# Last edge pass of a graph network: the finished rows go to DRAM in order, and are scattered to the result in the following stage

## The chip, the cores and the metric

The kernel runs on one core of one Trainium2 chip. The core has five engines that run side by side: TensorE (matmuls; PE in the profile, with its weight loads PEld), VectorE (DVE), ScalarE (ACT), GpSimd (POOL) and SyncE (SP, which here only issues transfers). Each works through its own instructions in order and waits on semaphores. Transfers between DRAM and the on-chip memory SBUF are moved by 16 DMA engines. The metric is device time in microseconds.

## The reference

x has 50,000 nodes of 256 numbers. There are 25,000 edges, sorted by destination. The reference is, cut to what matters:

```python
# graph part: three layers, each  h = x @ W ; out = sum over edges and self loops of h[src]*norm ; + b ; gelu after the first two
x = x + gnn(layernorm(x), edges, W1, b1, W2, b2, W3, b3)
# routed feed-forward: the rows of the highest weights alone are processed
z = layernorm(x)
weights = z @ wr + br
idx = top_k(weights, 25000)[:24999]
x = x + z + scatter(idx, (gelu(z[idx] @ w1 + b1) @ w2 + b2) * weights[idx])
```

Here z + x stands for the row itself plus its layer norm: with r = 1/sqrt(variance + eps) and m the mean, x + z = x * (1 + r) - m * r. Rows that are not chosen end as this.

## The kernel before, in words

After a short look at the order of the edges the kernel has four parts, one after the other. All engines join at the end of each.

1. The **node pass** (to some 1350 us) computes all three layers for every node as if it had no edge. Most nodes have none, so it also writes x * (1 + r) - m * r for every row to the result.
2. The **edge passes**, layers 0, 1 and 2 (from some 1350, 1800 and 2170 us), correct the nodes that have edges. The edges stand in ET = 196 tiles of 128. One visit of a loop handles one tile in each of several stages, and each stage runs a fixed number of visits (its lag) behind the first. In layer 2 GpSimd gathers the source rows (`fetch`, L967, into `msg`); VectorE adds the carry from the tile before (`carry`, L1110); TensorE sums rows of one destination (L1015); VectorE adds the node's own row (`add_own`, L1125); TensorE transposes (L1025) and multiplies by the weights (L1039, L389 to L391), with ScalarE (L1057) and VectorE (L1133) splitting the operand into a high and a low part. VectorE then adds the residual `xe` into `x2` (L1143), takes statistics (`bn_stats` L1147, `bn_aggr` L1151) and the dot product with `wr` (`route`, L1174). For each four tiles VectorE adds eps (L1158), GpSimd takes the power -1/2 (L999) and VectorE makes shift and scale (L1166, L1168). ScalarE finishes the row (`finish_tile`, L1072), and GpSimd scatters it to the result (`put`, L980), with rows that are not the last of their destination dropped by a bound on the index.
3. The **selection** (from 2853 us) finds the threshold of the highest weights on VectorE by bisection, and writes lists of the chosen rows. GpSimd prepares a table `meta` of four numbers for each row.
4. The **expert stage** (from 3097 us) gathers the chosen rows from the result, runs the feed-forward network on them and scatters them back.

In layer 2 the lags are: VectorE carry 0, add_own 1, low part 2, residual 4, statistics 5, aggregate 6, eps and route 7, scales 10; ScalarE high part 1, finish 14; GpSimd put 16. In what follows, visit i of an engine is the pass of its loop in which the stage of lag 0 has tile i. SyncE's program for layer 2 is, for each tile i in order, the load of `own` (L935) and then that of `xe` (L946). Both go into rings of four, so each waits for its buffer:

```python
def load_own(layer):
    def stage(v):
        at_least(sp, tot_done, total(layer, v) - RING + 1)   # add_own of tile i-4 is done
        ...
def load_x(v):
    alone(sp, x2e_done, v.n - RING + 1)                      # residual of tile i-4 is done
    ...
```

In the selection GpSimd's last three lines are these (L1325 to L1327). `c_meta` reaches 2 with VectorE's reciprocal (L1469), which stands after the bisection and after the loops that make the lists:

```python
pool.wait_ge(c_meta, 2)
g.tensor_tensor(meta[:, :, :, 1], rs3[:, :, :], rec3[:, :, :], ALU.mult)
g.tensor_tensor(meta[:, :, :, 3], shift3[:, :, :], rec3[:, :, :], ALU.mult).then_inc(c_meta, 1)
```

SyncE waits in the selection for this last `c_meta` and then stores `meta` to DRAM (L1282).

Of the kernel before, what the change touches and what calls it, by code (L numbers as in the profile page):

```python
# [12 lines left out]
P = 128  # L13
RING = 4
# [54 lines left out]
def gnn_ffn(nc, x, src, dst, W1, b1, W2, b2, W3, b3, wr, br, w1, fb1, w2, fb2, out):  # L69
# [21 lines left out]
    with ExitStack() as ctx:  # L91
# [15 lines left out]
        def dram(name, shape, dt=F32):  # L107
            return nc.dram_tensor(name, shape, dt, kind="Internal").ap()
# [4 lines left out]
        rows = [dram(f"rows{l}", (ROWS if l else EXT, D)) for l in range(3)]  # L113
        x_dst = dram("x_dst", (ET * P, D))
        turned_dst = dram("turned_dst", (ET, P))
        last_at = dram("last_at", (EXT, 1))
# [741 lines left out]
        with phase() as block:  # L858
# [21 lines left out]
        x2 = ring("x2", [P, U, D])  # L880
        stats3 = ring("stats3", [P, RING, 6])
        mv3 = ring("mv3", [P, U, 2])
        veps3 = ring("veps3", [P, ET])
# [3 lines left out]
        (e_pro, e_ready, same_done, carry_done, sum_done, tot_done, et_done, eh_done, el_done, pz_done, eo_done, x2e_done,  # L887
         st3_done, mv3_done, eps3_done, pow3_done, sc3_done, dot3_done, fin3_done) = (sem(k) for k in (
            "e_pro", "e_ready", "same_done", "carry_done", "sum_done", "tot_done", "et_done", "eh_done", "el_done",
            "pz_done", "eo_done", "x2e_done", "st3_done", "mv3_done", "eps3_done", "pow3_done", "sc3_done", "dot3_done",  # L890
            "fin3_done"))
# [4 lines left out]
        ext3 = [None] + [r[EXT:ROWS, :].rearrange("(t p) d -> t p d", p=P) for r in rows[1:]]  # L896
        x_dst3 = x_dst.rearrange("(t p) d -> t p d", p=P)
        same_flat = same[:, :, :].rearrange("p t e -> p (t e)")
# [25 lines left out]
        with phase() as block:  # L924
            @block.sync
            def _(sp):
# [17 lines left out]
                def load_x(v):  # L944
                    alone(sp, x2e_done, v.n - RING + 1)
                    sp.dma_start(xe[:, v.at(RING), :], x_dst3[v.n]).then_inc(XE_LD[v.at(RING)], 16)  # L946

                for layer in range(2):
                    for s in range(RING):
                        at_least(sp, E_ST[s], 16 * layer * ROUNDS)  # L950
                    stages = [(load_own(layer) if layer else load_row, 0), (store_tile(layer), 6)]
                    plain(0, WARM4, ET, stages, RING)
                    turning(sp, WARM4, ET, stages, RING)
                    plain(ET, ET + 6, ET, stages, RING)
                for s in range(RING):
                    sp.wait_ge(E_ST[s], 32 * ROUNDS)
                last_visit(sp, [(load_own(2), 0), (load_x, 0)], 0)

            @block.gpsimd
            def _(pool):  # L960
# [14 lines left out]

                def put(t):

                    at_least(pool, OUT_ST[t % RING], 16 * (t // RING))
                    pool.wait_ge(fin3_done, t + 1)
                    g.indirect_dma_start(out=out, out_offset=bass.IndirectOffsetOnAxis(ap=emit_i[:, t:t + 1], axis=0),  # L980
                                         in_=x2[:, t % U, :], in_offset=None, bounds_check=N - 1,
                                         oob_is_err=False).then_inc(OUT_ST[t % RING], 16)

                for t in range(ET):
# [6 lines left out]
                for s in range(RING):  # L991
                    pool.wait_ge(E_ST[s], 32 * ROUNDS)
                for t in range(ET + 16):
                    if t < ET:
                        fetch(2, t)
                    q = (t - 11) // 4
                    if t >= 11 and t % 4 == 3 and q < ET // 4:
                        pool.wait_ge(eps3_done, q + 1)
                        g.tensor_tensor(rs_e[:, q * 4:q * 4 + 4], veps3[:, q * 4:q * 4 + 4], minus_half[:, 0:4],  # L999
                                        ALU.pow).then_inc(pow3_done, 1)  # L1000
                    if t >= 16:
                        put(t - 16)
                for s in range(RING):
                    pool.wait_ge(OUT_ST[s], 16 * ROUNDS)

# [43 lines left out]
            def _(act):  # L1049
# [11 lines left out]
                def gelu_tile(layer):  # L1061
# [4 lines left out]
                    return stage  # L1066

                def finish_tile(v):

                    act.wait_ge(dot3_done, v.n + 1)  # L1070
                    alone(act, sc3_done, v.turn(4) + 1)
                    nc.scalar.activation(x2[:, v.at(U), :], x2[:, v.at(U), :], ACT.Identity, bias=shift_e[:, bass.ds(v.n, 1)],  # L1072
                                         scale=one_e[:, bass.ds(v.n, 1)]).then_inc(fin3_done, 1)

                visits(act, lambda layer: [(high_tile(layer), 1), (gelu_tile(layer), 2)], 2)
                last_visit(act, [(high_tile(2), 1), (finish_tile, 14)], 14)

            @block.vector
            def _(dve):
# [58 lines left out]
                def residual_tile(v):  # L1138
                    dve.wait_ge(XE_LD[v.at(RING)], 16 * (v.turn(RING) + 1))
                    if not isinstance(v.n, int) or v.n >= U:  # L1140
                        dve.wait_ge(OUT_ST[v.at(RING)], 16 * (v.turn(RING) - U // RING + 1))
                    dve.wait_ge(pz_done, total(2, v) + 1)
                    v_.tensor_tensor(x2[:, v.at(U), :], pZ[v.at(2)][:, 0:D], xe[:, v.at(RING), :], ALU.add).then_inc(x2e_done, 1)  # L1143

                def statistics(v):
                    dve.wait_ge(x2e_done, v.n + 1)
                    v_.bn_stats(stats3[:, v.at(RING), :], x2[:, v.at(U), :]).then_inc(st3_done, 1)  # L1147

                def aggregate(v):
                    alone(dve, st3_done, v.n + 1)  # L1150
                    v_.bn_aggr(mv3[:, v.at(U), :], stats3[:, v.at(RING), :]).then_inc(mv3_done, 1)  # L1151

                def add_eps(v):

                    if v.at(4) == 3:
                        dve.wait_ge(mv3_done, v.n + 1)
                        first = v.at(U) - 3
                        v_.tensor_scalar(veps3[:, bass.ds(v.n - 3, 4)], mv3[:, first:first + 4, 1], EPS, None,  # L1158
                                         ALU.add).then_inc(eps3_done, 1)

                def scales(v):

                    if v.at(4) == 3:
                        first = v.at(U) - 3
                        dve.wait_ge(pow3_done, v.turn(4) + 1)
                        v_.scalar_tensor_tensor(out=shift_e[:, bass.ds(v.n - 3, 4)], in0=mv3[:, first:first + 4, 0], scalar=-1.0,  # L1166
                                                in1=rs_e[:, bass.ds(v.n - 3, 4)], op0=ALU.mult, op1=ALU.mult)
                        v_.tensor_scalar(one_e[:, bass.ds(v.n - 3, 4)], rs_e[:, bass.ds(v.n - 3, 4)], 1.0, None,  # L1168
                                         ALU.add).then_inc(sc3_done, 1)

                def route(v):
                    dve.wait_ge(mv3_done, v.n + 1)
                    at_least(dve, dot3_done, v.n - 1)
                    v_.scalar_tensor_tensor(out=junk3[:, v.at(2), :], in0=x2[:, v.at(U), :], scalar=mv3[:, v.at(U), 0:1],  # L1174
                                            in1=wr_row[:, :], op0=ALU.subtract, op1=ALU.mult,
                                            accum_out=dot_e[:, bass.ds(v.n, 1)]).then_inc(dot3_done, 1)
# [9 lines left out]
        with phase() as block:  # L1186
# [53 lines left out]
        tallies_i = sb("tallies_i", [P, 2], I32)  # L1240

        f1_in = sb("f1_in", [P, KC, H])
        f1_hi = sb("f1_hi", [P, KC, H], F32R)
# [24 lines left out]
            "f_got", "f_split", "c_step", "c_cnt", "c_tot", "c_bits", "c_ready", "c_take", "c_spill", "c_spill_st",  # L1268
            "c_spread", "c_lift", "c_iota", "c_w", "c_meta", "c_meta_st"))
        NUMBER_DIGITS = -(-N.bit_length() // 2)  # L1270

        with phase() as block:
            @block.sync
            def _(sp):
                sp.dma_start(f1_in[:, :, :], w1.rearrange("(k p) n -> p k n", p=P)).then_inc(f_got, 16)
                sp.dma_start(f2_in[:, :, :], w2.rearrange("(k p) n -> p k n", p=P)).then_inc(f_got, 16)
                with nc.allow_non_contiguous_dma(reason="a bias to columns"):
                    sp.dma_start(fb1_col[:, :], fb1.rearrange("(k p) -> p k", p=P)).then_inc(f_got, 16)
                sp.dma_start(fb2_row[:, :], fb2.rearrange("(o n) -> o n", o=1).to_broadcast([P, D])).then_inc(f_got, 16)
                sp.wait_ge(c_w, 1)  # L1280
                sp.wait_ge(c_meta, 3)
# [24 lines left out]
            def _(pool):  # L1306
# [461 lines left out]
```

## Time and profile before

| | |
|---|---|
| time before, median of 3 runs | 4548.15 us (4543.95 to 4549.99) |
| the profiled execution: its time | 4551.85 us |
| the profiled execution: span from first to last instruction | 4549.6 us |
| granted TensorE clock, mean over the span | 0.91 |
| busy: PE, DVE, ACT, POOL | 80%, 62%, 45%, 60% |
| bytes moved by DMA | 632.50 MB, mean 139 GB/s |

Times inside the profile are counted from the start of the span. "Idle before, releaser" after a row is how long the engine stood still just before it and what ended that. A granted clock of 1.00 is TensorE at 2.4 GHz throughout, 0.50 is 1.2 GHz throughout.

### The profile page before, as it was taken

To read this page: it belongs to the slowest core of one execution; us is meant where nothing else is said; L and a number is where in the kernel's file an instruction comes from. 1 tells how busy PE (TensorE), PEld (TensorE's weight loads), DVE (VectorE), ACT (ScalarE), POOL (GpSimd) and SP (SyncE) were. 2 spreads that over 40 slices of the span, in tenths; PEclk is the share of its full clock that TensorE was granted. 3 is DMA by queue.
4 is the path that set the end of the run, shared out by engine and by line. 5 is a ranking of instruction groups with operands and counts; after the bars stand their busy time and mean duration, and the time that the engine had idled before them with its cause. 6 is when DMAs were issued, how large, how long until landed. Compare 5 with 4: busy or idle time off the path is not lost. (4 is left out here: it accounts for less than half of the span.)

```text
span 4549.6 us, 89772 instructions
## 1 busy us (share of the span) xinstructions
PE 3646.9 (80%) x24452; PEld 3314.1 (73%) x24452; DVE 2822.5 (62%) x8601; ACT 2067.8 (45%) x3939; POOL 2714.4 (60%) x2804
## 2 busy tenths in 40 slices
PE   5998999999976676899766665005999998999997
PEld 4998999999965565788555554005888888888887
DVE  4888888888865565677667666564444444444443
ACT  2776777777753333444222222003444444444443
POOL 5884777877877777555576666004444444444444
PEclk8999999999989999999888887557999999999999
DMA  6997888986646667788444454001111111111110
GB/s 107 202 220 244 300 288 285 302 265 213 211 138 183 184 184 184 216 243 252 137 139 143 146 151 136 22 0 39 38 37 39 39 37 41 38 37 39 38 27 14
DMA packets 449859, 632.50 MB, mean 139 GB/s; under 512 B 94371, under 2 KB 274234, under 8 KB 449374
## 3 DMA queue, kind: packets, MB, share of 16 engines
q1 hardware_dynamic: 342386, 429.13, 31.2%
q0 software_dynamic: 102736, 199.29, 16.4%
q8 instruction: 154, 2.52, 0.2%
q14 instruction: 183, 1.50, 0.1%
q10 hardware_dynamic: 4400, 0.05, 0.1%
HBM read 302.90 MB, written 337.60 MB: 141 GB/s over the span
## 5 line engine op out<-in xcount | busy, mean ns | idle before, releaser
L1015 PE MATMUL bank<-msg,same 128*128 128x256 f32 x1176 | 419.9, 442 | 386.6 <-DVE msg L1110 346.9
L1711 DVE TENSOR_TENSOR hid_lo<-hid,hid_hi 128x512 fp32r<-128x512 f32 x416 | 287.8, 692 | 710.1 <-ACT hid_hi L1672 710.1
L389 PE MATMUL bank<-w_hi,xt_hi 128*128 128x256 f32 x2352 | 658.2, 280 | 0.0
L391 PE MATMUL bank<-w_hi,xt_lo 128*128 128x256 f32 x2352 | 657.6, 280 | 0.0
L390 PE MATMUL bank<-w_lo,xt_hi 128*128 128x256 f32 x2352 | 654.9, 278 | 0.0
L1057 ACT ACTIVATE et_hi<-bank 128x256 fp32r<-128x256 f32 x588 | 225.7, 384 | 808.8 <-PE bank L1025 808.8
L1110 DVE SCALAR_TENSOR_TENSOR msg<-bank,carry_by,msg 128x256 f32<-128x256 f32 x585 | 282.7, 483 | 462.4 <-DMA msg<-rows,got_src 220.8
L1668 ACT ACTIVATE hid<-bank,fb_col 128x512 f32<-128x512 f32 x416 | 285.9, 687 | 586.9 <-PE bank L1609 586.9
L1015 PEld LDWEIGHTS bank<-msg,same 128*128 128x128 f32 x1176 | 199.1, 211 | 450.4 <-issue 421.4
L967 POOL DMA_INDIRECT msg<-rows,got_src x392 | 381.2, 973 | 211.0 <-PE bank L1015 140.4
L740 DVE TENSOR_TENSOR xt_lo<-bank,xt_hi 128x512 fp32r<-128x512 f32 x588 | 400.1, 680 | 168.7 <-ACT xt_hi L631 168.2
L1623 PE MATMUL bank<-f_hi,hid_hi 128*128 128x256 f32 x1664 | 495.3, 298 | 0.0
L1625 PE MATMUL bank<-f_hi,hid_lo 128*128 128x256 f32 x1664 | 488.9, 294 | 0.0
L1626 PE MATMUL bank<-f_lo,hid_hi 128*128 128x256 f32 x1664 | 488.0, 293 | 0.0
L1567 POOL DMA_INDIRECT out_dram<-y,put_i x208 | 214.2, 1030 | 457.2 <-DVE y L1723 424.8
L390 PEld LDWEIGHTS bank<-w_lo,xt_hi 128*128 128x128 f32 x2352 | 447.2, 190 | 31.4
L389 PEld LDWEIGHTS bank<-w_hi,xt_hi 128*128 128x128 f32 x2352 | 448.8, 191 | 0.0
L391 PEld LDWEIGHTS bank<-w_hi,xt_lo 128*128 128x128 f32 x2352 | 446.0, 190 | 0.0
L631 ACT ACTIVATE xt_hi<-bank 128x512 fp32r<-128x512 f32 x588 | 343.9, 588 | 83.5 <-PE bank L583 82.6
L1623 PEld LDWEIGHTS bank<-f_hi,hid_hi 128*128 128x128 f32 x1664 | 339.4, 204 | 15.7
L390 PE MATMUL bank<-w_lo,et_hi 128*128 128x256 f32 x1176 | 350.8, 298 | 0.0
L391 PE MATMUL bank<-w_hi,et_lo 128*128 128x256 f32 x1176 | 349.5, 297 | 0.0
(281 smaller groups left out, 10973.3 us busy)
## 6 DMA issues: line engine op xcount, KB each, us to landing
rows<-hid SPq DMA_DIRECT2D x392, 256.0 KB
rows<-n SPq DMA_DIRECT2D x196, 256.0 KB
rows<-eo SPq DMA_DIRECT2D x392, 128.0 KB
own<-rows SPq DMA_DIRECT2D x392, 128.0 KB
xin<-in_x_dram SPq DMA_DIRECT2D x195, 256.0 KB, 3.2
out_dram<-xin SPq DMA_DIRECT2D x195, 256.0 KB, 4.0
x_dst<-xd SPq DMA_DIRECT2D x98, 256.0 KB, 4.6
xe<-x_dst SPq DMA_DIRECT2D x196, 128.0 KB, 2.1
```

Of the source, the lines that this page charges most:

```text
L389: nc.tensor.matmul(out_ps, hi(k), whi(k), start=False, stop=False, skip_group_check=True)
L390: nc.tensor.matmul(out_ps, hi(k), wlo(k), start=False, stop=False, skip_group_check=True)
L391: last = nc.tensor.matmul(out_ps, lo(k), whi(k), start=False, stop=(k == KC - 1), skip_group_check=True)
L631: nc.scalar.activation(xt_hi[:, l, v.at(2), :, :].rearrange("p k c -> p (k c)"), pT[l][:, :], ACT.Copy).then_inc(xh_done[l], 1)
L740: v_.tensor_tensor(xt_lo[:, l, v.at(2), :, :].rearrange("p k c -> p (k c)"), pT[l][:, :], xt_hi[:, l, v.at(2), :, :].rearrange("p k c -> p ...
L967: g.indirect_dma_start(out=msg[:, t % RING, :], out_offset=None, in_=rows[layer], in_offset=bass.IndirectOffsetOnAxis(ap=ids, axis=0)).the ...
L1015: t_.matmul(pS[v.at(2)][:, 0:D], same[:, v.n, :], msg[:, v.at(RING), :], start=True, stop=True).then_inc(sum_done, 1)
L1623: t_.matmul(y_ps, hid_hi[:, s, rr], f2_hi[:, f, :], start=(f == 0 and r % 2 == 0), stop=False, skip_group_check=True)
L1625: t_.matmul(y_ps, hid_lo[:, s, rr], f2_hi[:, f, :], start=False, stop=False, skip_group_check=True)
L1626: last = t_.matmul(y_ps, hid_hi[:, s, rr], f2_lo[:, f, :], start=False, stop=last_f, skip_group_check=True)
L1668: nc.scalar.activation(hid[:, f % 2, :], pA[f % 2][:, :], ACT.Gelu_apprx_tanh, bias=fb1_col[:, f:f + 1]).then_inc(act_done, 1)
L1711: v_.tensor_tensor(hid_lo[:, f % 4, :], hid[:, f % 2, :], hid_hi[:, f % 4, :].bitcast(F32), ALU.subtract).then_inc(hl_done, 1)
```

## The change

In layer 2 the finished row no longer goes from GpSimd to the result. SyncE stores it in order of the edges to a new DRAM tensor `edge_out`, as a third step of its visit behind the two loads (lag 22), and GpSimd's `put` is taken out. In the selection SyncE loads the 196 tiles back into a ring `xo` of 14, and GpSimd scatters them to the result, behind its three lines of `meta`. VectorE's two statistics operations are taken out: the residual add becomes a `scalar_tensor_tensor` that also gives the row sum, each four tiles' row sums become minus the mean, and ScalarE squares the row with this as bias and sums up (lag 8). The lags of route, eps, scales, power, and finish grow.

```diff
+        edge_out = dram("edge_out", (ET * P, D))
...
+                def store_edge(v):
+                    sp.wait_ge(fin3_done, v.n + 1)
+                    sp.dma_start(edge_out3[v.n], x2[:, v.at(U), :]).then_inc(OUT_ST[v.at(RING)], 16)
...
-                last_visit(sp, [(load_own(2), 0), (load_x, 0)], 0)
+                last_visit(sp, [(load_own(2), 0), (load_x, 0), (store_edge, 22)], 22)
+                for s in range(RING):
+                    sp.wait_ge(OUT_ST[s], 16 * ROUNDS)
...
-                def put(t):
-
-                    at_least(pool, OUT_ST[t % RING], 16 * (t // RING))
-                    pool.wait_ge(fin3_done, t + 1)
-                    g.indirect_dma_start(out=out, out_offset=bass.IndirectOffsetOnAxis(ap=emit_i[:, t:t + 1], axis=0),
-                                         in_=x2[:, t % U, :], in_offset=None, bounds_check=N - 1,
-                                         oob_is_err=False).then_inc(OUT_ST[t % RING], 16)
...
-                for t in range(ET + 16):
+                for t in range(ET + 18):
                     if t < ET:
                         fetch(2, t)
-                    q = (t - 11) // 4
-                    if t >= 11 and t % 4 == 3 and q < ET // 4:
+                    q = (t - 17) // 4
+                    if t >= 17 and t % 4 == 1 and q < ET // 4:
                         pool.wait_ge(eps3_done, q + 1)
...
-                    if t >= 16:
-                        put(t - 16)
-                for s in range(RING):
-                    pool.wait_ge(OUT_ST[s], 16 * ROUNDS)
...
+                def spread_tile(v):
+
+                    alone(act, sq3_done, v.n - 1)
+                    alone(act, mean3_done, v.turn(4) + 1)
+                    nc.scalar.activation(junk_a[:, v.at(2), :], x2[:, v.at(U), :], ACT.Square,
+                                         bias=minus_mean[:, bass.ds(v.n, 1)],
+                                         accum_out=square_e[:, bass.ds(v.n, 1)]).then_inc(sq3_done, 1)
...
-                last_visit(act, [(high_tile(2), 1), (finish_tile, 14)], 14)
+                last_visit(act, [(high_tile(2), 1), (spread_tile, 8), (finish_tile, 19)], 19)
...
-                    v_.tensor_tensor(x2[:, v.at(U), :], pZ[v.at(2)][:, 0:D], xe[:, v.at(RING), :], ALU.add).then_inc(x2e_done, 1)
-
-                def statistics(v):
-                    dve.wait_ge(x2e_done, v.n + 1)
-                    v_.bn_stats(stats3[:, v.at(RING), :], x2[:, v.at(U), :]).then_inc(st3_done, 1)
-
-                def aggregate(v):
-                    alone(dve, st3_done, v.n + 1)
-                    v_.bn_aggr(mv3[:, v.at(U), :], stats3[:, v.at(RING), :]).then_inc(mv3_done, 1)
+                    v_.scalar_tensor_tensor(out=x2[:, v.at(U), :], in0=pZ[v.at(2)][:, 0:D], scalar=1.0,
+                                            in1=xe[:, v.at(RING), :], op0=ALU.mult, op1=ALU.add,
+                                            accum_out=sum_e[:, bass.ds(v.n, 1)]).then_inc(x2e_done, 1)
+
+                def mean(v):
+
+                    if v.at(4) == 3:
+                        dve.wait_ge(x2e_done, v.n + 1)
+                        v_.tensor_scalar(minus_mean[:, bass.ds(v.n - 3, 4)], sum_e[:, bass.ds(v.n - 3, 4)], -1.0 / D, None,
+                                         ALU.mult).then_inc(mean3_done, 1)
...
-                last_visit(dve, [(carry(2), 0), (add_own(2), 1), (low_tile(2), 2), (residual_tile, 4), (statistics, 5),
-                                 (aggregate, 6), (add_eps, 7), (route, 7), (scales, 10)], 10)
+                last_visit(dve, [(carry(2), 0), (add_own(2), 1), (low_tile(2), 2), (residual_tile, 4), (mean, 5), (route, 9),
+                                 (add_eps, 10), (scales, 15)], 15)
...
+        XO = 14
+        xo = sb("xo", [P, XO, D])
...
+                for t in range(ET):
+                    at_least(sp, XO_ST[t % XO], 16 * (t // XO))
+                    sp.dma_start(xo[:, t % XO, :], edge_out3[t]).then_inc(XO_LD[t % XO], 16)
                 sp.wait_ge(c_w, 1)
                 sp.wait_ge(c_meta, 3)
...
                 g.tensor_tensor(meta[:, :, :, 3], shift3[:, :, :], rec3[:, :, :], ALU.mult).then_inc(c_meta, 1)
+
+                for t in range(ET):
+                    pool.wait_ge(XO_LD[t % XO], 16 * (t // XO + 1))
+                    g.indirect_dma_start(out=out, out_offset=bass.IndirectOffsetOnAxis(ap=emit_i[:, t:t + 1], axis=0),
+                                         in_=xo[:, t % XO, :], in_offset=None, bounds_check=N - 1,
+                                         oob_is_err=False).then_inc(XO_ST[t % XO], 16)
+                for s in range(XO):
+                    pool.wait_ge(XO_ST[s], 16 * (ET // XO))
```

## Rows read from the trace of the kernel before

**Rows 1.** Busy time by stretch: layer 0, then layer 2; PEclk, DMA share, GB/s last.

```profile
1600.00:1700.00 100.00, 69.70 (x436) 58.88 (x434) 58.71 (x159) 30.44 (x80) 75.63 (x81) 0.98 0.70 186
2500.00:2600.00 100.00, 65.71 (x326) 54.27 (x324) 70.01 (x257) 26.87 (x60) 67.32 (x66) 0.83 0.48 146
```

**Rows 2.** Groups by line, 2360 to 2700 us, layer 2.

```profile
L980 POOL DMA_INDIRECT out_dram<-x,emit_i x99 | 101.3, 1023 | 49.1 <-issue 27.9 <-ACT x L1072 21.2
...
L967 POOL DMA_INDIRECT msg<-rows,got_src x100 | 100.4, 1004 | 30.5 <-issue 23.5 <-PE bank L1015 6.7 <-ACT x L1072 0.3
...
L1072 ACT ACTIVATE x<-x,shift_e,one_e 128x256 f32<-128x256 f32 x100 | 60.1, 601 | 0.0
...
L1057 ACT ACTIVATE et_hi<-bank 128x256 fp32r<-128x256 f32 x100 | 38.4, 384 | 250.9 <-PE bank L1025 250.9
...
L999 POOL TENSOR_TENSOR rs_e<-veps,minus_half 128x4 f32<-128x4 f32 x25 | 30.0, 1199 | 28.9 <-DVE veps L1158 28.9
...
L1168 DVE TENSOR_SCALAR one_e<-rs_e x25 | 4.8, 191 | 0.0
```

**Rows 3.** Timeline, VectorE: the first and the last of layer 2's 195 carries.

```profile
2177.70 0.48 DVE L1110 SCALAR_TENSOR_TENSOR msg<-bank,carry_by,msg 128x256 f32<-128x256 f32 x1 [10.46 <-DMA msg<-rows,got_src]
...
2820.75 0.48 DVE L1110 SCALAR_TENSOR_TENSOR msg<-bank,carry_by,msg 128x256 f32<-128x256 f32 x1 [1.46 <-DMA msg<-rows,got_src]
```

**Rows 4.** Timeline, VectorE, two visits of layer 2 before its first put.

```profile
2192.87 0.48 DVE L1110 SCALAR_TENSOR_TENSOR msg<-bank,carry_by,msg 128x256 f32<-128x256 f32 x1
2193.27 0.47 DVE L1125 SCALAR_TENSOR_TENSOR tot<-own,own_by,bank 128x256 f32<-128x256 f32 x1
...
2193.99 0.41 DVE L1143 TENSOR_TENSOR x<-bank,xe 128x256 f32<-128x256 f32 x1
2194.32 0.41 DVE L1147 BATCH_NORM_STATS2 stats<-x 128x6 f32<-128x256 f32 x1
...
2194.74 0.45 DVE L1174 SCALAR_TENSOR_TENSOR junk<-x,mv,wr_row 128x256 f32<-128x256 f32 x1
2195.12 0.08 DVE L1174 DVE_READ_ACCUMULATOR junk<-x,mv,wr_row 128x1 f32 x1
2195.12 0.48 DVE L1110 SCALAR_TENSOR_TENSOR msg<-bank,carry_by,msg 128x256 f32<-128x256 f32 x1
...
2198.01 0.48 DVE L1125 SCALAR_TENSOR_TENSOR tot<-own,own_by,bank 128x256 f32<-128x256 f32 x1 [0.17 <-DMA own<-rows]
```

**Rows 5.** Timeline, layer 2: a residual and SyncE's two issues behind it.

```profile
2508.20 0.41 DVE L1143 TENSOR_TENSOR x<-bank,xe 128x256 f32<-128x256 f32 x1
...
2508.83 0.33 SPq L946 DMA_DIRECT2D xe<-x_dst  x1
...
2509.43 0.33 SPq L935 DMA_DIRECT2D own<-rows  x1
```

**Rows 6.** Loads of xe: 2360 to 2700 us; then 2185 to 2190 us.

```profile
DMA to landing us min/median/max: 1.9/2.1/2.8
...
DMA to landing us min/median/max: 2.4/3.0/3.7
```

**Rows 7.** Timeline, end of the selection and start of the expert stage.

```profile
3079.58 5.49 POOL L1326 TENSOR_TENSOR meta<-rs,rec 128x588 f32<-128x588 f32 x1 [218.03 <-DVE rec L1469]
...
3085.03 3.49 POOL L1327 TENSOR_TENSOR meta<-shift,rec 128x588 f32<-128x588 f32 x1
...
3096.56 1.28 ACT L1651 ACT_TABLE_LOAD   x1 [230.54 <-PEq L1272]
```

**Rows 8.** Timeline, GpSimd: first and last of seven puts back to back.

```profile
2837.57 0.98 POOL L980 DMA_INDIRECT out_dram<-x,emit_i  x1 [0.30 <-DMA out_dram<-x,emit_i]
...
2845.29 0.98 POOL L980 DMA_INDIRECT out_dram<-x,emit_i  x1 [0.30 <-issue]
```

**Rows 9.** Timeline, TensorE: two row sums of layer 2, at 1.2 GHz.

```profile
2501.13 1.05 PE L1015 MATMUL bank<-msg,same 128*128 128x256 f32 x2
...
2503.90 0.69 PE L1015 MATMUL bank<-msg,same 128*128 128x256 f32 x2
```

More of the change, by code:

```diff
@@ L880, in gnn_ffn @@
         x2 = ring("x2", [P, U, D])
-        stats3 = ring("stats3", [P, RING, 6])
-        mv3 = ring("mv3", [P, U, 2])
+        sum_e = ring("sum_e", [P, ET])
+        minus_mean = ring("minus_mean", [P, ET])
+        square_e = ring("square_e", [P, ET])
+        junk_a = ring("junk_a", [P, 2, D])
         veps3 = ring("veps3", [P, ET])
@@ L887, in gnn_ffn @@
         (e_pro, e_ready, same_done, carry_done, sum_done, tot_done, et_done, eh_done, el_done, pz_done, eo_done, x2e_done,
-         st3_done, mv3_done, eps3_done, pow3_done, sc3_done, dot3_done, fin3_done) = (sem(k) for k in (
+         mean3_done, sq3_done, eps3_done, pow3_done, sc3_done, dot3_done, fin3_done) = (sem(k) for k in (
             "e_pro", "e_ready", "same_done", "carry_done", "sum_done", "tot_done", "et_done", "eh_done", "el_done",
-            "pz_done", "eo_done", "x2e_done", "st3_done", "mv3_done", "eps3_done", "pow3_done", "sc3_done", "dot3_done",
+            "pz_done", "eo_done", "x2e_done", "mean3_done", "sq3_done", "eps3_done", "pow3_done", "sc3_done", "dot3_done",
             "fin3_done"))
@@ L896, in gnn_ffn @@
         ext3 = [None] + [r[EXT:ROWS, :].rearrange("(t p) d -> t p d", p=P) for r in rows[1:]]
-        x_dst3 = x_dst.rearrange("(t p) d -> t p d", p=P)
+        x_dst3, edge_out3 = (a.rearrange("(t p) d -> t p d", p=P) for a in (x_dst, edge_out))
         same_flat = same[:, :, :].rearrange("p t e -> p (t e)")
@@ L1153, in add_eps @@
+                def mean(v):
[3 more added lines that the diff above has]
+                                         ALU.mult).then_inc(mean3_done, 1)
                 def add_eps(v):
                     if v.at(4) == 3:
[L1156 to L1159, printed above, removed]
+                        dve.wait_ge(sq3_done, v.n + 1)
+                        v_.tensor_scalar(veps3[:, bass.ds(v.n - 3, 4)], square_e[:, bass.ds(v.n - 3, 4)], 1.0 / D, EPS,
+                                         ALU.mult, ALU.add).then_inc(eps3_done, 1)
@@ L1161, in scales @@
                 def scales(v):
                     if v.at(4) == 3:
-                        first = v.at(U) - 3
                         dve.wait_ge(pow3_done, v.turn(4) + 1)
-                        v_.scalar_tensor_tensor(out=shift_e[:, bass.ds(v.n - 3, 4)], in0=mv3[:, first:first + 4, 0], scalar=-1.0,
-                                                in1=rs_e[:, bass.ds(v.n - 3, 4)], op0=ALU.mult, op1=ALU.mult)
+                        v_.tensor_tensor(shift_e[:, bass.ds(v.n - 3, 4)], minus_mean[:, bass.ds(v.n - 3, 4)],
+                                         rs_e[:, bass.ds(v.n - 3, 4)], ALU.mult)
@@ L1171, in route @@
                 def route(v):
-                    dve.wait_ge(mv3_done, v.n + 1)
                     at_least(dve, dot3_done, v.n - 1)
-                    v_.scalar_tensor_tensor(out=junk3[:, v.at(2), :], in0=x2[:, v.at(U), :], scalar=mv3[:, v.at(U), 0:1],
-                                            in1=wr_row[:, :], op0=ALU.subtract, op1=ALU.mult,
+                    alone(dve, mean3_done, v.turn(4) + 1)
+                    v_.scalar_tensor_tensor(out=junk3[:, v.at(2), :], in0=x2[:, v.at(U), :],
+                                            scalar=minus_mean[:, bass.ds(v.n, 1)],
+                                            in1=wr_row[:, :], op0=ALU.add, op1=ALU.mult,
                                             accum_out=dot_e[:, bass.ds(v.n, 1)]).then_inc(dot3_done, 1)
@@ L1269, in gnn_ffn @@
             "c_spread", "c_lift", "c_iota", "c_w", "c_meta", "c_meta_st"))
+        XO_LD, XO_ST = sems("xo_ld", XO), sems("xo_st", XO)
         NUMBER_DIGITS = -(-N.bit_length() // 2)
```

## The prediction, made before the changed kernel was run

> **What bounds the kernel now.** I read the busy time by stretch first, because the change touches two stages and each has its own limit. In layer 2 no engine is full: TensorE 66%, VectorE 70%, GpSimd 67% [rows 1]. The groups of that stretch say who sets the pace. Take GpSimd's work for four tiles, with the idle time ahead of each instruction: four gathers of 1.004 us and 0.305 idle (30.5 over 100), four puts of 1.023 and 0.496, one power of 1.199 and 1.156. That is 5.24 + 6.08 + 2.36 = 13.67 us, or 3.42 us a tile [rows 2]; 100 tiles in 340 us are 3.4. So GpSimd's list of instructions is the loop, and its idle time is waiting for the others inside it. Over the whole layer VectorE's carries run from 2177.70 to 2820.75, and 194 steps make that 3.315 us a tile [rows 3]; it is a little less than 3.4 because the first puts start 16 tiles late.
>
> The second place is the end of the selection. GpSimd stands idle there for 218.03 us, until VectorE's reciprocal at L1469 [rows 7]. That looks like free room for a scatter. But the row names what ends the idle time, and this wait stands ahead of the new scatter in GpSimd's program: engines run in order, so the scatter starts behind it. The reader should see the two end times: GpSimd's last instruction of the stage ends at 3085.03 + 3.49 = 3088.52, and the next stage begins at 3096.56. Only 8 us are left to hide in.
>
> **The scatter in its new place.** There are 196 puts. Where puts follow each other alone, six steps take 2845.29 - 2837.57 = 7.72 us, 1.287 each [rows 8]. From 3088.8 the last of 196 is issued 195 x 1.287 = 251.0 us later, and a landing (taken like a load's, 2.5 us, between 2.1 and 3.0 [rows 6]) ends it at 3342.3. Against 3096.3 that is 246 us more. Bounds: 1.28 us (0.98 and 0.30 of wait, [rows 8]) to 1.33 (1.023 in the midst of layer 2 and 0.305 as between its gathers, [rows 2]) a put, 244 to 254. The loads from edge_out don't add to it: a slot of xo is in use for a landing, a load (3.0 at most in the median [rows 6]) and SyncE's issue, under 7 us, and comes round after 14 x 1.287 = 18 us. SyncE's store of meta is queued behind the load of the last tile, which waits for put 181; it goes out some 18 us before the last put, which covers it. Nothing on GpSimd stands behind the scatter in this stage, but all engines wait for its end.
>
> **Layer 2 without the puts.** GpSimd has four gathers and a power left: 4 x 1.31 + 1.4 = 6.6 us for four tiles, 1.66 a tile, so the pace passes to another. The trace has a stretch that shows it: before the first put VectorE runs visits with no gap, carry to carry 2192.87 to 2195.12, 2.25 us [rows 4]. From that the change takes statistics and aggregate, 2194.74 - 2194.32 = 0.42. It adds an accumulator's read (0.08 in the route [rows 4]), and one small operation more for four tiles; eps, mean, shift and scale at up to 0.19 each [rows 2] are at most 0.19 a tile, of which that visit held none. VectorE's floor is so 1.91 to 2.10 us, and I take 2.03.
>
> A longer loop stands beside it. SyncE works through own, xe, store in one list. Its load of xe waits for the residual of visit i, and the load of own for the next tile is queued behind it, although its own buffer has long been free; add_own needs this two visits on. Before, that loop has slack at 3.3 us a tile; at 2.25 it already bites, 0.17 us of waiting for own [rows 4]. Its length, step by step: from add_own's start to the residual's 2193.99 - 2193.27 = 0.72 [rows 4]; the residual with its sum about 0.50 (0.41 before, 0.46 for the route with its read); 0.22 from its end to SyncE's issue of xe, and 0.60 from issue to issue [rows 5]. The new store stands between, with one more 0.60, and it is here that SyncE's added work costs. Its wait for the finished row is met early, since finish runs three visits ahead of it. Sum: 0.72 + 0.50 + 0.22 + 0.60 + 0.60 = 2.64, and then own's landing L, for two visits. A load lands in 2.1 us in this layer and in 3.0 where the loads crowd [rows 6], which gives 2.37 and 2.82 us a tile. As more bytes will move in each us, I take 2.5 between them: (2.64 + 2.5) / 2 = 2.57 us a tile.
>
> The gain is then 194 x (3.315 - 2.57) = 144.5 us. At the end of the layer 16 puts of 1.287 [rows 8] vanish, 21 us, and eight squares and five finishes of 0.6 [rows 2] come in, 8 us, each partly beside other work: between 13 us less and 8 more, and I take 0.
>
> **The rest.** ScalarE's square costs nothing on the path: with 0.384 for the high part and 0.601 each for finish and square (like the finish, a square reads one number per row as bias), and 0 to 0.6 for reading the accumulator, ScalarE has 1.6 to 2.2 us of work a tile, and now idles 2.5 us a tile [rows 2]; without that cover it would set the pace at 2.2. The power moves to six tiles later with its eps, so that GpSimd no longer waits 1.156 us for it [rows 2]; off the path either way.
>
> TensorE: at 1.2 GHz it needs 2503.90 - 2501.13 = 2.77 us from row sum to row sum [rows 9], more than 2.57. But layer 0, with about 2.5 us a tile (two gathers each, 81 in 100 us) and TensorE 70% busy, was granted 0.98 [rows 1], nearly all at 2.4 GHz. I count no loss.
>
> **Sum.** 246 - 144.5 = 101.5 us longer. Against the profiled execution's own time, 4551.85 us (2.25 us around the span), this is 4653; that execution was 3.7 us above the median shown, so 4649 us.
>
> **Rivals.** With T us a tile the change in time is 246 - 194 x (3.315 - T), and it turns at T = 2.05.
>
> *Not slower:* loads of own land so early that SyncE's loop never binds, and VectorE's floor decides, at T = 1.91 to 2.05: 27 us faster to even, 4521 to 4548. It needs L of 1.5 or less; 1.9 is the shortest seen [rows 6]. Short of that, at T from 2.05 to 2.37, it is even to 63 us slower.
>
> *TensorE at 1.2 GHz:* T = 2.77 to 3.05 with some waiting, 140 to 195 us slower. For it: layer 2 was granted 0.83 [rows 1]; against it, layer 0.
>
> *The DMA engines are the limit, so that moving the put to SyncE changes no pace:* T stays 3.315 and the scatter is all loss, 246 us, 4794. Against it: 0.48 of the engines' time at 146 GB/s in layer 2, with 0.70 at 186 GB/s in layer 0 [rows 1]; at T = 2.57 four transfers of 128 KB a tile are 204 GB/s. The Trainium skill, DMA: Bandwidth & Descriptors, "Issuing engines are not separate DMA queues", speaks for this rival: transfers of every issuing engine share the same 16 DMA engines, and another issuer saves only sequencer time. By that rule the store would cost the engines what the put did, and only GpSimd's 1.3 us would be saved; the trace agrees that the engines are shared, but it is just GpSimd's sequence that set the pace.
>
> *Square needs another table than the high part and the finish:* two loads of 1.28 us [rows 7] a tile make ScalarE's 1.59 + 2.57 = 4.15 us the pace: 246 + 162 = 408 us slower, 4956. Against it: copy and identity share a table now, and the groups of layer 2 hold no load. The Trainium skill, ScalarE: Activation LUTs, "Table sets: the hidden batching unit", states that a change of set costs a load and that cheap functions stand in every set as filler; it doesn't name square among them, so it leaves this open.
>
> **Chances.** SyncE's loop at 2.37 to 2.82 (4607 to 4695): 70%. T between 2.05 and 2.37: 10%. Not slower: 5%. Clock: 8%. DMA engines: 4%. Tables: 2%. Something else: 1%. From 4580 to 4725 lie the first, two thirds of the second and most of the clock's: 83%. About 0.2% (9 us) is what a measurement of this kernel can tell from no change. Of the rival that isn't slower I give 2% to faster and 3% to the same.
>
> **What would show it.** Right: layer 2's carries 2.4 to 2.8 us apart, VectorE waiting for own ahead of add_own; GpSimd idle some 218 us in the selection and then 196 puts 1.29 us apart, the expert stage some 250 us after the lists are ready; the expert stage as long as before. Wrong: puts issued during the bisection, carries under 2.1 us apart, a residual that waits for the store of edge_out, or puts that wait for the loads of xo.

## The result, and the profile after

The changed kernel takes 4678.35 us (median of 4 runs, 4667.09 to 4680.97) against 4549.07 us of the kernel before, timed beside it: 1.0272 times as long, 95% interval 1.0258 to 1.0287. The profiled execution took 4680.97 us, with a span of 4679.2 us and a granted clock of 0.91.

Where the 129.6 us between the two spans lie follows from five instants that both traces have: layer 2's first and last carry, VectorE's first instruction of the selection, the table load that opens the expert stage, and the end.

| stretch | before | after | difference |
|---|---|---|---|
| start to layer 2's first carry | 2177.70 | 2185.21 | +7.5 |
| first to last carry, 194 steps | 643.05 (3.315 a tile) | 522.40 (2.693) | -120.7 |
| last carry to the selection | 32.86 | 23.16 | -9.7 |
| selection to the expert stage | 242.95 | 494.78 | +251.8 |
| expert stage | 1453.0 | 1453.6 | +0.6 |

The first row has nothing of the change in it. Over the 14 traces of this study, whose programs are alike up to there, that instant lies between 2172.6 and 2187.1 us. So 7.5 of the 28 us by which the spans differ more than forecast (129.6 against 101.5) are scatter between runs.

First the selection, against [rows 7]. The timeline shows GpSimd's wait, the two products, the first and the last put, SyncE's store of `meta`, and the expert stage's first instruction:

```profile
2956.39 5.49 POOL L1337 TENSOR_TENSOR meta<-rs,rec 128x588 f32<-128x588 f32 x1 [217.68 <-DVE rec L1488]
2961.83 3.48 POOL L1338 TENSOR_TENSOR meta<-shift,rec 128x588 f32<-128x588 f32 x1
2965.49 1.12 POOL L1342 DMA_INDIRECT out_dram<-xo,emit_i  x1 [0.18 <-issue]
...
3199.94 0.37 SPq L1293 DMA_DIRECT2D meta_dram<-meta  x1
...
3214.79 0.97 POOL L1342 DMA_INDIRECT out_dram<-xo,emit_i  x1 [0.30 <-DMA out_dram<-xo,emit_i]
...
3225.55 1.28 ACT L1670 ACT_TABLE_LOAD   x1 [481.76 <-PEq L1280]
```

GpSimd is idle for the same 218 us as before, and then issues 196 puts (3214.79 - 2965.49) / 195 = 1.278 us apart. What follows the products took 8 us in [rows 7] and takes 260 here. Its last 10 us are not puts: L1280, where the engines join at the end of the stage, shows in the view by source line what GpSimd's sequencer does there (duration in ns, then the start; DRAIN stands at the join and, as e14 below shows, lasts past the engine's last work):

```profile
L1280 POOLq COMPARE_BRANCH  x1: 43/43/43, 3217.2 to 3217.2; - x1
L1280 POOLq DRAIN  x1: 7897/7897/7897, 3217.4 to 3217.4; - x1
```

The puts have landed by 3217.2, and GpSimd's drain then takes 7.90 us more, to 3225.3, before the other engines go on.

Layer 2, against [rows 1 to 5]: a stretch by windows (the last three numbers are granted clock, DMA share, GB/s), then groups, then waits (total, times, longest), all between 2300 and 2600 us:

```profile
2300.00:2500.00 200.00, 148.19 (x794) 106.50 (x793) 146.15 (x576) 100.20 (x289) 89.25 (x90) 0.94 0.65 190
```

```profile
L1130 DVE SCALAR_TENSOR_TENSOR tot<-own,own_by,bank 128x256 f32<-128x256 f32 x108 | 51.8, 480 | 74.6 <-DMA own<-rows 74.1
...
L1069 ACT ACTIVATE junk_a<-x,minus_mean 128x256 f32<-128x256 f32 x107 | 53.9, 503 | 1.8 <-DVE minus_mean L1156 0.5 <-issue 0.2
L1069 ACT ACTIVATION_READ_ACCUMULATOR junk_a<-x,minus_mean (+1 forms) x107 | 20.2, 189 | 0.0
...
L976 POOL DMA_INDIRECT msg<-rows,got_src x107 | 105.3, 984 | 155.0 <-PE bank L1012 150.3 <-issue 4.7
```

```profile
DVE tot L1130 <- DMA own<-rows: 74.1, 89, 3.1
...
SPq L61 <- DVE x L1148: 87.9, 90, 2.1
```

The wait has changed sides. GpSimd, which set the pace before, now stands idle for 155 of 300 us ahead of its gathers, and VectorE waits for `own` in 89 of 108 tiles. SyncE waits as often for VectorE's residual (L61 is the helper that waits ahead of the x load). Two engines that wait for each other are a circle, and the timeline shows its steps:

```profile
2440.14 0.42 DVE L1148 SCALAR_TENSOR_TENSOR x<-bank,xe 128x256 f32<-128x256 f32 x1
...
2440.78 0.33 SPq L949 DMA_DIRECT2D xe<-x_dst  x1
...
2441.37 0.35 SPq L953 DMA_DIRECT2D edge_out<-x  x1
...
2441.99 0.33 SPq L938 DMA_DIRECT2D own<-rows  x1
2442.28 0.48 DVE L1130 SCALAR_TENSOR_TENSOR tot<-own,own_by,bank 128x256 f32<-128x256 f32 x1 [0.92 <-DMA own<-rows]
...
2445.10 0.48 DVE L1130 SCALAR_TENSOR_TENSOR tot<-own,own_by,bank 128x256 f32<-128x256 f32 x1 [0.80 <-DMA own<-rows]
```

From the residual to the x load's issue 0.64 us, to the store 0.59, to the own load 0.62, and 3.11 from there to the add_own that waited for it (the second one; each own load is for the tile after next). Over the layer, 152 of the 196 add_own instructions waited for their load, and started 2.11 to 4.73 us after its issue, 2.89 in the mean.

### The profile page after: what moved, and what is told of

It reads as the page before. It is cut to its first block and busy times, and to the rows that moved or that the text cites. A ratio compares the mean times of both kernels' runs of the same rounds, so it can differ in the third digit from the quotient of the medians.

```text
span 4679.2 us, 90984 instructions
## 1 busy us (share of the span) xinstructions
PE 3606.6 (77%) x24452; PEld 3246.5 (69%) x24452; DVE 2762.8 (59%) x8454; ACT 2163.2 (46%) x4331; POOL 2690.3 (57%) x2804
## 5 line engine op out<-in xcount | busy, mean ns | idle before, releaser
L1012 PE MATMUL bank<-msg,same 128*128 128x256 f32 x1176 | 389.3, 414 | 212.6 <-DVE msg L1115 175.0
L1642 PE MATMUL bank<-f_hi,hid_hi 128*128 128x256 f32 x1664 | 495.2, 298 | 0.0
L1616 PE MATMUL bank<-ident,nx 128*128 128x128 f32 x424 | 86.1, 369 | 395.1 <-DVE nx L1715 395.1
L1012 PEld LDWEIGHTS bank<-msg,same 128*128 128x128 f32 x1176 | 184.9, 196 | 255.9 <-issue 224.6
L1616 PEld LDWEIGHTS bank<-ident,nx 128*128 128x128 f32 x424 | 66.6, 186 | 417.8 <-DVE nx L1715 417.8
L1130 DVE SCALAR_TENSOR_TENSOR tot<-own,own_by,bank 128x256 f32<-128x256 f32 x588 | 279.1, 475 | 121.4 <-DMA own<-rows 120.0
```

The costliest lines, as they stand in the source:

```text
L1012: t_.matmul(pS[v.at(2)][:, 0:D], same[:, v.n, :], msg[:, v.at(RING), :], start=True, stop=True).then_inc(sum_done, 1)
L1642: t_.matmul(y_ps, hid_hi[:, s, rr], f2_hi[:, f, :], start=(f == 0 and r % 2 == 0), stop=False, skip_group_check=True)
```

## The experiments

Twelve more kernels were run. "A tile" is first to last carry of layer 2 over 194; "selection" is VectorE's first instruction of it to the expert stage's table load. The last two were run once. Differences between runs are worked out from the ratios, at 4549 us, because not all ran on the same chip.

| run | us | ratio to before, 95% | a tile, us | selection, us |
|---|---|---|---|---|
| before | 4549 | 1 | 3.315 | 243.0 |
| changed | 4678.4 | 1.0272 (1.0258 to 1.0287) | 2.693 | 494.8 |
| e1_store_first | 4635.4 | 1.0183 (1.0164 to 1.0202) | 2.478 | 494.7 |
| e2_x_later | 4543.7 | 0.9982 (0.9972 to 0.9991) | 2.024 | 494.9 |
| e3_scatter_ahead | 4455.0 | 0.9786 (0.9769 to 0.9802) | 2.662 | 277.4 |
| e4_old_statistics | 4734.8 | 1.0399 (1.0381 to 1.0416) | 2.998 | 495.2 |
| e5_both_mended | 4319.5 | 0.9505 (0.9489 to 0.9521) | 2.016 | 276.5 |
| e8_old_statistics_late | 4671.8 | 1.0283 (1.0266 to 1.0300) | 2.708 | 494.8 |
| e9_old_statistics_x_later | 4594.7 | 1.0110 (1.0093 to 1.0127) | 2.334 | 494.7 |
| e10_statistics_alone | 4491.5 | 0.9886 (0.9870 to 0.9903) | 2.977 | 242.6 |
| e11_late_lags_alone | 4481.1 | 0.9853 (0.9837 to 0.9869) | 2.920 | 242.6 |
| e12_some_puts_early | 4304.2 | 0.9465 (0.9449 to 0.9481) | 2.030 | 249.6 |
| e13_half_the_puts | 4547.6 | | 2.662 | 369.8 |
| e14_filled_join | 4679.0 | | 2.681 | 497.9 |

**Is it SyncE's circle?** Two edits of one line, first the store taken out of the circle, then the circle cut (the notes behind # here and below are not part of the kernels):

```diff
-                last_visit(sp, [(load_own(2), 0), (load_x, 0), (store_edge, 22)], 22)
+                last_visit(sp, [(load_own(2), 0), (store_edge, 22), (load_x, 0)], 22)   # e1
+                last_visit(sp, [(load_own(2), 0), (load_x, 2), (store_edge, 24)], 24)   # e2
```

> SyncE's order in a visit of layer 2 becomes own load, store, x load, in place of own load, x load, store. The x load (which waits for VectorE's residual) and the own load of the next visit are then neighbours, and the store's 0.6 us leaves the circle add_own, residual, x load, own load, landing. Theory (the circle sets the 2.69 us a tile of layer 2): two tiles take 0.6 us less, so a tile 2.39 us, 194 x 0.3 = 58 us gone, about 4620 us. Rival (the pace is set by how much the transfers move, or by VectorE's or ScalarE's work): nothing moves on those, 4670 to 4685 us.

> SyncE starts the x load two visits later (and the store two later), so that the residual that it waits for is long done and the own loads no longer stand behind it. Theory (the circle sets the pace): the circle is gone and layer 2 goes at VectorE's work, 2.0 to 2.25 us a tile, so 85 to 135 us less than the changed kernel: 4545 to 4595 us. Rival (transfers' volume sets the pace at 2.69 us a tile): 4670 to 4685 us. Rival (GpSimd's two operations and its wait for the matmuls are next): 2.4 to 2.5 us a tile, 4620 to 4640 us.

e1 gains 40 of the 58 us expected; a tile takes 2.478 us. Its own loads take longer, 3.06 us from issue to the waiting add_own (132 of them) instead of 2.89. More bytes move in each us, 211 GB/s between 2300 and 2500 us against 190; that this is the reason is not shown. The longer landing gives back 0.17 of the store's 0.6 us in two tiles, and leaves (0.6 - 0.17) / 2 = 0.215 a tile, as measured. e2's rows between 2300 and 2600 us (waits; the windows' row is for 2300 to 2500) say that the circle is gone:

```profile
DVE tot L1130 <- DMA own<-rows: 2.4, 6, 0.8
...
SPq L61 <- DVE x L1148: 8.3, 33, 0.4
```

```profile
2300.00:2500.00 200.00, 175.88 (x1059) 142.47 (x1058) 189.31 (x773) 133.40 (x386) 128.55 (x121) 0.97 0.86 255
```

VectorE is 95% busy at 2.02 us a tile; e9 below shows that it sets this pace. The same transfers now run at 255 GB/s, so at 190 GB/s the DMA engines were not the limit. The Trainium skill, DMA: Bandwidth & Descriptors, "Issuing engines are not separate DMA queues", calls the sequencer time that another issuer saves usually small beside the transfer. Here it was not small for the loop: the puts' 1.3 us a tile off GpSimd's list, and SyncE's stores in their place, took a tile from 2.920 to 2.708 us (e11 and e8 below), where SyncE's circle stopped it.

**Is it the place of the scatter?** e3 moves the loop over the 196 puts up by three lines, ahead of the wait for the reciprocal (its new place is shown):

```diff
+                for t in range(ET):
+                    pool.wait_ge(XO_LD[t % XO], 16 * (t // XO + 1))
+                    g.indirect_dma_start(out=out, ...).then_inc(XO_ST[t % XO], 16)
                 pool.wait_ge(c_meta, 2)
                 g.tensor_tensor(meta[:, :, :, 1], rs3[:, :, :], rec3[:, :, :], ALU.mult)
```

> In the selection GpSimd's 196 puts stand ahead of its wait for VectorE's softmax, and not behind it. Theory (the puts cost only because they start at the end of a 218 us idle time of GpSimd): they run from about 2740 to 2991 us beside VectorE's selection, the two multiplies follow at about 3000 and the next stage starts near 3010 in place of 3225.6 us: 216 us less, about 4462 us. Rival (busy VectorE and GpSimd share something, and either's work stretches): puts of 1.6 us end near 3055, or the selection itself ends later, 4500 to 4530 us. Rival (the transfers of the rows back in are the bound, and not GpSimd's issue): each put waits for its row's landing, and the end moves by the same amount as the reads allow, over 4530 us.

The timeline of e3:

```profile
2735.41 1.12 POOL L1338 DMA_INDIRECT out_dram<-xo,emit_i  x1 [2.50 <-DMA xo<-edge_out]
...
2991.38 1.45 POOL L1342 TENSOR_TENSOR meta<-rs,rec 128x588 f32<-128x588 f32 x1
2992.77 1.44 POOL L1343 TENSOR_TENSOR meta<-shift,rec 128x588 f32<-128x588 f32 x1
3002.38 1.28 ACT L1670 ACT_TABLE_LOAD   x1 [264.50 <-PEq L1280]
```

The selection falls from 494.8 to 277.4 us, 217 less (216 expected). The puts take (2991.38 - 2735.41) / 196 = 1.306 us beside a busy VectorE, so nearly what they took behind the wait. With this one edit the changed kernel is 2.1% faster than the kernel before.

**What are the new statistics worth?** e4 keeps the store and the scatter, but goes back to the old statistics with the old lags. e8 is e4 with the lags of the changed kernel, and e9 is e8 with e2's line:

```diff
-                for t in range(ET + 16):        # e4; GpSimd's power in visit 4q + 11
-                    q = (t - 11) // 4
+                for t in range(ET + 18):        # e8; in visit 4q + 17
+                    q = (t - 17) // 4
...
-                                 (aggregate, 6), (add_eps, 7), (route, 7), (scales, 10)], 10)
+                                 (aggregate, 6), (route, 9), (add_eps, 10), (scales, 15)], 15)
```

> Only half of the change: the rows are stored in order by SyncE and scattered in the selection, but the edge tile's mean and variance come from VectorE's statistics instructions as in the kernel before (no Square on ScalarE, no sum with the residual). Theory (SyncE's circle binds layer 2 in the changed kernel, and VectorE's saving of about 0.42 us a tile lies beside it): VectorE's work of some 2.3 us a tile is still below 2.69, the time stays, 4665 to 4690 us. Rival (VectorE's work sets the pace): 194 x 0.42 = 81 us more, about 4760 us.

e4 came out between the two, at 4735 us, so neither held. Its GpSimd groups, from 2300 to 2600 us, name a third thing:

```profile
L974 POOL DMA_INDIRECT msg<-rows,got_src x99 | 96.0, 969 | 27.4 <-issue 27.4
L998 POOL TENSOR_TENSOR rs_e<-veps,minus_half 128x4 f32<-128x4 f32 x25 | 30.0, 1199 | 151.4 <-DVE veps L1153 151.4
```

GpSimd waits 6 us ahead of each power, and the next gathers stand behind it in order. With the old lags eps of four tiles comes in VectorE's visit 4q + 10, and the gather for visit 4q + 12 stands behind the power that waits for it. So there was a second circle, through eps, power, gather and carry. e8, which moves only the lags, bears this out.

> As the run with the old statistics, but with the lags of the changed kernel: eps at 10, GpSimd's power at 17, scales at 15, finish at 19. Theory (that run went at 3.00 us a tile because GpSimd, no longer held by the puts, ran into its wait for eps, and its gathers left late; VectorE's saved work was not what it lacked): the pace goes back to SyncE's circle, 2.69 us a tile, about 4675 us. Rival (VectorE's two statistics instructions, 0.42 us a tile, are what it lacked): stays at 4725 to 4740 us.

> The same as the run before (old statistics, late lags), with SyncE's x load two visits later. Theory (without SyncE's circle VectorE's work sets the pace, and the old statistics cost it 0.3 to 0.4 us a tile): 2.3 to 2.4 us a tile against 2.02, 58 to 75 us more than the run with the x load later alone: 4600 to 4620 us. Rival (another engine or the transfers stop it at 2.0 as well): about 4545 us.

With the late lags alone (e8) the wait for eps falls to 11.6 us and the time is the changed kernel's, 1.0283 against 1.0272. So under SyncE's circle the new statistics buy nothing, and the later lags buy 53 us. Without the circle (e9 against e2) the new statistics are worth 58 us: 2.334 against 2.024 us a tile, as VectorE is the limit there and waits for nothing of weight.

**The other half alone, and its lags alone.** e10 has the new statistics and lags with GpSimd's puts still in layer 2, at lag 21. e11 is the kernel before with nothing but the lags:

> The other half of the change alone: sums with the residual and Square on ScalarE with their lags, while GpSimd still scatters each tile to the result in layer 2 (at lag 21) and the selection is as before. Theory (in the kernel before GpSimd's list of gathers and puts set the pace, so work taken from VectorE buys nothing): 3.3 us a tile, five more visits of lag at the end, 4545 to 4565 us. GpSimd's wait for eps (28.9 us in 100 tiles before) may go with the later power: then up to 55 us less, 4495 us. Rival (VectorE's work counted): 80 us less, 4470 us.

> The kernel before with nothing but the later lags of the changed one in layer 2 (route 9, eps 10, scales 15, finish 19, GpSimd's power 17, put 21): statistics, scatter and selection as before. Theory (the half with the statistics gained 52 us because GpSimd no longer waits for eps ahead of its power, 1.16 us in four tiles, and not because VectorE has less to do): about the same 3.0 us a tile, 4490 to 4505 us. Rival (the shorter work of VectorE makes its products ready earlier): 3.3 us a tile, 4540 to 4560 us; both in part: between these.

The lags alone gain 1.5% (4481 us, some more than the 4490 to 4505 expected), the new statistics with them 1.1%. So the whole gain comes from the lags, as e11's rows for GpSimd, from 2360 to 2700 us, show beside [rows 2]:

```profile
L980 POOL DMA_INDIRECT out_dram<-x,emit_i x115 | 117.8, 1025 | 43.5 <-issue 34.7 <-ACT x L1072 8.8
L967 POOL DMA_INDIRECT msg<-rows,got_src x114 | 115.0, 1009 | 34.8 <-issue 30.2 <-ACT x L1072 3.4 <-PE bank L1015 1.2
L999 POOL TENSOR_TENSOR rs_e<-veps,minus_half 128x4 f32<-128x4 f32 x29 | 30.4, 1049 | 0.6
```

The 1.16 us of waiting ahead of each power are gone, and the puts wait 0.38 us instead of 0.50. GpSimd's list with its idle time is 2.98 us a tile by these groups. In it GpSimd now waits for other engines for some 14 of 340 us, where it was 57 in [rows 2]; the rest of its idle time is its own issue. So its list is still the limit.

**Both costs taken out.** e5 joins e2's and e3's edits. e12 also puts every seventh tile in layer 2, from GpSimd, 24 visits behind its gather:

```diff
                         g.tensor_tensor(rs_e[:, q * 4:q * 4 + 4], ...).then_inc(pow3_done, 1)
+                    if t >= 24 and (t - 24) % 7 == 0:
+                        put(t - 24)
...
-                for t in range(ET):
+                for k, t in enumerate(t for t in range(ET) if t % 7):
```

In e12 VectorE's residual also waits for the early put of the tile whose slot of `x2` it takes.

> The two edits that each took out one cost, together: SyncE's x load two visits later, and the 196 puts ahead of GpSimd's wait for the softmax. Theory (the two costs are apart, one in layer 2 and one at the end of the selection): the savings add, 4678 - 135 - 223 = about 4320 us, with the next stage at some 2865 us; the selection now ends at about 2818 and the puts about 2857, so some 40 us of the scatter stay uncovered. Rival (with a shorter layer 2 something takes back a part): over 4340 us.

> As the run with both edits, and GpSimd scatters every seventh tile (28 of 196) already in layer 2, 24 visits behind its gather; the selection's scatter is 168 long. Theory (what is left of the scatter's price is the part that outlasts the selection, some 40 us, and GpSimd has idle time in layer 2 at 2.0 us a tile): 168 puts of 1.31 us end near 2817 us, with the end of VectorE's selection, and the next stage starts near 2828 in place of 2863: 35 us less, about 4285 us. Rival (a put of 1.3 us in a visit of 2.0 us delays the gathers of that visit, which layer 2 pays for): no gain or a loss, 4310 to 4340 us.

e5 takes 4319.5 us, as summed from the single edits (ratio 0.9505, and 0.9496 from those of the changed kernel, e2 and e3). e12 gains 18 us more, not 35. Its 28 puts cost layer 2 nothing that can be told apart (2.030 against 2.016 us a tile). But the end moved from the puts to VectorE:

```profile
2820.13 0.97 POOL L1351 DMA_INDIRECT out_dram<-xo,emit_i  x1 [0.30 <-issue]
2828.96 5.48 POOL L1355 TENSOR_TENSOR meta<-rs,rec 128x588 f32<-128x588 f32 x1 [7.86 <-DVE rec L1501]
2834.40 3.49 POOL L1356 TENSOR_TENSOR meta<-shift,rec 128x588 f32<-128x588 f32 x1
```

```profile
L1293 POOLq DRAIN  x1: 13859/13859/13859, 2829.7 to 2829.7; - x1
...
L1293 DVEq DRAIN  x1: 805/805/805, 2844.9 to 2844.9; - x1
```

GpSimd now waits 7.86 us for the reciprocal, and its products take 9.0 us again instead of 2.9; the selection also starts 6.5 us later (26.5 us behind layer 2's last carry, against 20.0 in e5). I had placed the reciprocal at 2817 us; beside the puts VectorE needs 232.5 us for what took 225.5 in the changed kernel. The stage is now opened by VectorE, whose part of the join (L1293) ends at 2845.7, behind GpSimd's at 2843.5. In e5 VectorE was through 28.7 us ahead of GpSimd (2834.3 against 2862.9), so 35 us were more than there was to gain.

**The join.** e13 scatters and loads back the first 98 tiles only, so half of the rows never reach the result. e14 adds one fill of the free ring, `g.memset(xo[:, :, :], 0.0)`, behind the wait for the last put:

> The changed kernel with the first 98 of the 196 tiles scattered and loaded back; the rows of the second half never reach the result. Theory (GpSimd's issue of 1.278 us a put is the price): 98 x 1.278 = 125 us less from the lists to the next stage, 260 - 125 = 135 us, about 4553 us. For the 7.9 us that GpSimd's join takes after the last put: if it grows with the number of puts it falls to about 4, if it doesn't it stays at 7.9.

> The changed kernel with one GpSimd fill of the free ring xo (128 x 3584 numbers) behind the wait for the last put, ahead of the join at the end of the selection. If the join's 7.9 us are something left from the puts that goes on beside other work of GpSimd, the fill of 2 to 7 us hides in it and the next stage starts as before, about 260 us after the lists. If the join starts its 7.9 us only when GpSimd has nothing more to run, the stage starts later by the fill.

Half the puts shorten the selection by 125.0 us. The drain stays (e13):

```profile
L1280 POOLq DRAIN  x1: 8060/8060/8060, 3082.4 to 3082.4; - x1
```

and the fill is not hidden in it (e14, the timeline, and the drain by source line, which includes the fill; 3.09 + 7.9 = 11.0):

```profile
3213.19 3.09 POOL L1347 MEMSET xo<- 128x3584 f32 x1 [1.51 <-DMA out_dram<-xo,emit_i]
```

```profile
L1280 POOLq DRAIN  x1: 11006/11006/11006, 3213.2 to 3213.2; - x1
```

So here the join's 7.9 us start when GpSimd has run its last instruction, and don't grow with the puts. It is not so in every run: the last section has e12 and the kernel before.

## Why the prediction was right, and where its numbers were off

The time, 4678 us for a forecast of 4649, lies in the range, and the likeliest case is the one that came: the scatter behind the selection costs more than layer 2 gains, and SyncE's circle sets layer 2's pace. e3 shows the first half and e1 and e2 the second. Step by step:

- *The scatter, +246 us.* Measured +251.8. The puts came 1.278 us apart (1.287 taken), and without the join the sum would have been 2 us too large. The loads back and the store of `meta` were hidden, as forecast; the store went out 14.9 us before the last put, not 18, as the load ahead of it waits until put 181 has landed. What the sum left out is the drain of 7.9 us behind the last put. The trace of before had one to show, if not of this length: the join at the end of layer 2 stands there behind the last puts.

```profile
L924 POOLq DRAIN  x1: 4463/4463/4463, 2847.9 to 2847.9; - x1
```

- *Layer 2, -144.5 us.* Measured -120.7, so 24 us too much gain, the largest miss. The step is the landing of `own`: taken as 2.5 us, it was 2.89 us from issue to the waiting add_own. The short steps held: the residual to the x load is 0.64 us (0.72 taken), the two issues 1.21 (1.20). With them the circle gives (0.72 + 0.64 + 1.21 + 2.89) / 2 = 2.73 us a tile, and 2.69 came, with 152 of 196 tiles waiting. VectorE's floor, taken as 2.03, was 2.02 in e2.
- *The end of the layer, 0 within -13 and +8.* Measured -9.7.
- *GpSimd's list as the loop.* The sum of 13.67 us for four tiles counts one engine's busy and idle time, and for any engine of a loop these add up to the loop's time. So the sum shows nothing by itself. What bears the reading out is that GpSimd waits for others in only 57 of 340 us there, and that less work on VectorE buys nothing (e10 against e11).
- *The power's later place, "off the path either way".* This was wrong twice. In the kernel before GpSimd's list was the path and the wait for eps a part of it: the lags alone are worth 1.5% (e11). In the changed kernel the old place would have cost 53 us (e4 against e8). Of the layer's 0.62 us a tile, the later lags are worth 0.40 alone (e11), the puts' move 0.21 more (e8) and the new statistics 0.015; with the puts moved first it is 0.32 (e4), then 0.29 for the lags. The prediction gave the whole gain to the puts. That its sum came out near all the same is luck: the change brought along the lags that it had taken to be worth nothing.
- *Square, no cost.* 0.50 us and 0.19 for reading its accumulator, with 1.66 us of ScalarE's work in 2.7. No table load stands in layer 2; the nearest lie at 1353.3 and 3225.6 us. The Trainium skill, ScalarE: Activation LUTs, "Table sets: the hidden batching unit", left open whether square shares the set; this trace shows that it did here.
- *TensorE's clock, no loss.* Granted 0.94 in layer 2, so some 88% of the time at 2.4 GHz and the rest at 1.2, with TensorE 74% busy; before it was 0.83 at 66% [rows 1]. No run tests what the rest costs.
- *The rivals.* DMA engines as the limit: excluded by e2. Not slower: e2 reaches the pace that it needs, 2.02, but only with the order of SyncE's loads changed. The ends of the likeliest case, 4607 and 4695, are 4 and 3 us below what its own formula gives at 2.37 and 2.82 us a tile; nothing hangs on it.

## What to carry to other kernels

Work moved under an idle engine is hidden only if it stands ahead of the wait that makes the engine idle: the same 196 puts cost 252 us behind that wait and 34 us ahead of it. When one engine's list stops setting the pace, look for the next circle through queues that issue in order, and ask of each load whether the one queued ahead of it waits for something that the load itself does not need. And lags are a price of their own: try them alone before crediting the work that moved with them, as here they carried all that the new statistics seemed to gain while GpSimd set the pace.

## What the runs showed of the hardware that was not expected

GpSimd's drain at the join took 7.9 us in the changed kernel (8.06 with half the puts, 7.9 behind the end of a fill), where 196 puts had ended just before. The nearer GpSimd's last transfer lay, the later it ended. In e3 and e5, with the last put just ahead of the two products, it ended 7.93 us behind the second one. In e12, with 17.8 us from the last put's start to the end of the products, it ended 5.64 us behind them, and in the kernel before, whose last put lay some 240 us back, 0.08. Puts are not needed for it: at the join of layer 2 in the changed kernel, where GpSimd's last transfer is a gather, 23 us back, it took 6.19 us. At that join of the kernel before it took 4.46, right behind puts, so the distance is not all. What goes on in it stays open.

The two products of `meta` took 5.49 and 3.48 us in the changed kernel and 1.45 and 1.44 in e3; eleven of the other traces are as the changed kernel, e5 as e3. In the first case VectorE runs beside them, in its timeline:

```profile
2958.36 2.23 DVE L1491 TENSOR_TENSOR f_lo<-f_in,f_hi 128x2048 fp32r<-128x2048 f32 x1
2960.51 3.51 DVE L1492 TENSOR_TENSOR f_lo<-f_in,f_hi 128x2048 fp32r<-128x2048 f32 x1
```

In e3 and e5, where these two ran beside puts and not beside the products, the second took 2.28 us. The Trainium skill, SBUF — State Buffer, "Who interferes with whom", states that a VectorE instruction with two inputs in SBUF contends with a GpSimd instruction that reads SBUF. These rows agree, though no run here changed one of the two alone.
